# Low parts of the expert weights: by subtraction on GpSimd and VectorE in place of negation and an accumulating DMA

### Which function is being tuned?

```python
# 1. recurrence over the 256 positions of a sequence (numerator and denominator scans), k = layernorm(x), v = ctx
x = x + tanh(g_xattn) * wkv(time_decay, time_first, layernorm(x), ctx)
# 2. mixture of experts on the normalised rows, top 2 of 8
n = layernorm(x)
combine = scatter(top2(softmax(n @ gate_w.T)))            # T x 8
h = gelu(n @ wd[e].T + bd[e]) * combine[:, e]             # for each expert e
out = sum_e(h @ wu[e].T) + combine @ bu + gelu(n @ ws_d.T + bs_d) @ ws_u.T + bs_u
x = x + tanh(g_ffn) * out
```

### What was edited?

All accumulating DMAs and all negations go. ScalarE makes every high part, nine pieces of `wu` among them. Low parts are `raw - hi` by tensor_tensor in pieces of 384 (392) or 512 columns: sixteen on GpSimd (ten of `wd`, six of `wu`) and five on VectorE (two of `wd`, and the three of `wu` that it had). In the first tile TensorE waits piece by piece for `wd_lo`. `rs2` of tile 1 now stands on GpSimd behind three pieces of `wu`.

```diff
@@ TensorE, down_low @@
-                if t == 0:
-                    pe.wait_ge(wd_lo_done[g], 16)
                 for c in range(NC):
+                    if t == 0 and (g < NG - 1 or c < NC // 2):
+                        pe.wait_ge(wd_lo_done[g], c + 1)
+                    elif t == 0:
+                        pe.wait_ge(wd_lo_late, c - NC // 2 + 1)
@@ ScalarE, order @@
             norm_hi(0)
             down_high(2, 1)
-            down_negate(2, 0)
-            down_negate(2, 1)
             exp_k(2)
+            for i in range(PER_G):
+                up_high(i)
             reciprocals(1, 0)
...
             gelu(0, 2)
+            up_high(3)
             h_out(0, 0)
-            up_high(6)
+            up_high(4)
+            up_high(5)
             h_out(0, 1)
-            up_high(7)
-            up_high(8)
+            for i in range(6, NH):
+                up_high(i)
@@ VectorE @@
+            def down_low(c):
+                dve.wait_ge(wd_hi_done, 2 * NG)
+                V.tensor_tensor(wd_at(wd_lo, NG - 1, c), wd_at(wd_raw, NG - 1, c), wd_at(wd_hi, NG - 1, c).bitcast(F32),
+                                ALU.subtract).then_inc(wd_lo_late, 1)
...
             present(1, 1)
+            for c in range(NC // 2, NC):
+                down_low(c)
             routing(0)
@@ GpSimd @@
-            def down_negate(g):
...
-                Q.tensor_scalar(wd_lo[:, at], wd_hi[:, at].bitcast(F32), -1.0, None,
-                                ALU.mult).then_inc(wd_neg_done[g], 2)
-            def down_residue(g):
...
-                Q.dma_start(wd_lo[:, at], wd_raw[:, at], accum_op=ALU.add).then_inc(wd_lo_done[g], 16)
-            def up_split(g):
...
-                Q.tensor_copy(hi, raw).then_inc(wu_hi_done[g], PER_G)
-                pool.wait_ge(wu_hi_done[g], PER_G)
-                Q.tensor_scalar(lo, hi.bitcast(F32), -1.0, None, ALU.mult).then_inc(wu_neg_done, 1)
-                pool.wait_ge(wu_neg_done, g + 1)
-                Q.dma_start(lo, raw, accum_op=ALU.add).then_inc(wu_lo_done[g], 16)
+            def down_low(g, c):
+                pool.wait_ge(wd_hi_done, 2 * g + c // 2 + 1)
+                Q.tensor_tensor(wd_at(wd_lo, g, c), wd_at(wd_raw, g, c), wd_at(wd_hi, g, c).bitcast(F32),
+                                ALU.subtract).then_inc(wd_lo_done[g], 1)
+            def up_low(i):
+                pool.wait_ge(wu_hi_done, i + 1)
+                Q.tensor_tensor(wu_lo[:, i, :], wu_raw[:, i, :], wu_hi[:, i, :].bitcast(F32),
+                                ALU.subtract).then_inc(wu_lo_done[i // PER_G], 1)
@@ GpSimd, order @@
             rstd1(1)
-            down_negate(0)
-            down_residue(0)
+            for c in range(NC):
+                down_low(0, c)
             rstd2(0)
-            down_negate(1)
-            down_residue(1)
             rstd1(2)
-            down_residue(2)
+            for c in range(NC):
+                down_low(1, c)
             weigh_ctx(2)
-            up_split(0)
+            down_low(2, 0)
+            down_low(2, 1)
             pool.wait_ge(parts_zero, 1)
             pool.wait_ge(share0_done, 1)
+            up_low(0)
             share_parts(0)
-            up_split(1)
+            for i in range(1, PER_G):
+                up_low(i)
             rstd2(1)
+            for i in range(PER_G, PER_G * POOL_UP):
+                up_low(i)
             rstd1(3)
```

More of the change, by code:

```diff
@@ L23 @@
 KB = 64
-DMA_UP = 2
+POOL_UP = 2
 EPS = 1e-5
@@ L137, in build @@
         out_done = [sem(f"out_done{t}") for t in range(NT)]
-        wd_hi_done, wd_neg_done = sem("wd_hi_done"), [sem(f"wd_neg_done{g}") for g in range(NG)]
-        wu_hi_done, wu_neg_done = [sem(f"wu_hi_done{g}") for g in range(NG)], sem("wu_neg_done")
+        wd_hi_done, wd_lo_late = sem("wd_hi_done"), sem("wd_lo_late")
+        wu_hi_done = sem("wu_hi_done")
         wd_lo_done = [sem(f"wd_lo_done{g}") for g in range(NG)]
@@ L325, in up_first @@
                 if t == 0:
-                    pe.wait_ge(wu_hi_done[g], PER_G)
+                    pe.wait_ge(wu_hi_done, PER_G * (g + 1))
                 at = range(PER_G * g, PER_G * (g + 1))
@@ L337, in up_last @@
                 if t == 0:
-                    pe.wait_ge(wu_lo_done[g], 16 if g < DMA_UP else PER_G)
+                    pe.wait_ge(wu_lo_done[g], PER_G)
                 for i in range(PER_G * g, PER_G * (g + 1)):
@@ L474, in down_high @@
                                      ACT.Copy).then_inc(wd_hi_done, 1)
[L476 to L479, removed]
             def place_bias(k, half, ready):
@@ L487, in up_high @@
                 act.wait_ge(wu_in[i // PER_G], 16)
-                nc.scalar.activation(wu_hi[:, i, :], wu_raw[:, i, :], ACT.Copy).then_inc(wu_hi_done[i // PER_G], 1)
+                nc.scalar.activation(wu_hi[:, i, :], wu_raw[:, i, :], ACT.Copy).then_inc(wu_hi_done, 1)
             nc.scalar.preload_act_table_set(EXP_TANH)
@@ L697, in up_low @@
             def up_low(i):
-                dve.wait_ge(wu_hi_done[i // PER_G], i % PER_G + 1)
+                dve.wait_ge(wu_hi_done, i + 1)
                 V.tensor_tensor(wu_lo[:, i, :], wu_raw[:, i, :], wu_hi[:, i, :].bitcast(F32),
                                 ALU.subtract).then_inc(wu_lo_done[i // PER_G], 1)
+            def down_low(c):
+                dve.wait_ge(wd_hi_done, 2 * NG)
+                V.tensor_tensor(wd_at(wd_lo, NG - 1, c), wd_at(wd_raw, NG - 1, c), wd_at(wd_hi, NG - 1, c).bitcast(F32),
+                                ALU.subtract).then_inc(wd_lo_late, 1)
             def scale(t, g):
@@ L776, in _ @@
             merge1(3)
-            for i in range(PER_G * DMA_UP, NH):
+            for i in range(PER_G * POOL_UP, NH):
                 up_low(i)
@@ L858, in share_parts @@
                                 ALU.subtract).then_inc(parts_step, 1)
-            def down_negate(g):
-                at = slice(GROUP_AT[g], GROUP_AT[g] + NC * GROUP[g])
-                pool.wait_ge(wd_hi_done, 2 * g + 2)
-                Q.tensor_scalar(wd_lo[:, at], wd_hi[:, at].bitcast(F32), -1.0, None,
-                                ALU.mult).then_inc(wd_neg_done[g], 2)
-            def down_residue(g):
-                at = slice(GROUP_AT[g], GROUP_AT[g] + NC * GROUP[g])
-                pool.wait_ge(wd_neg_done[g], 2)
-                Q.dma_start(wd_lo[:, at], wd_raw[:, at], accum_op=ALU.add).then_inc(wd_lo_done[g], 16)
-            def up_split(g):
-                at = slice(PER_G * g, PER_G * (g + 1))
-                raw, hi, lo = (w[:, at, :].rearrange("p n c -> p (n c)") for w in (wu_raw, wu_hi, wu_lo))
-                pool.wait_ge(wu_in[g], 16)
-                Q.tensor_copy(hi, raw).then_inc(wu_hi_done[g], PER_G)
-                pool.wait_ge(wu_hi_done[g], PER_G)
-                Q.tensor_scalar(lo, hi.bitcast(F32), -1.0, None, ALU.mult).then_inc(wu_neg_done, 1)
-                pool.wait_ge(wu_neg_done, g + 1)
-                Q.dma_start(lo, raw, accum_op=ALU.add).then_inc(wu_lo_done[g], 16)
+            def down_low(g, c):
[6 more added lines that the diff above has]
+                                ALU.subtract).then_inc(wu_lo_done[i // PER_G], 1)
             Q.memset(mhalf[:, :], -0.5).then_inc(mhalf_done, 1)
```

### What does the profiler show before the change?

One profiled execution on the slowest core, in us unless ns is written; L12 is line 12 of the kernel. 1 busy time (PEld: TensorE's weight loads), 2 busy tenths in 40 slices (PEclk: granted clock), 3 DMA queues, 4 the chain that ended last, 5 costly groups with the idle time before them and its releaser, 6 DMA issues.

```text
span 112.4 us, 1350 instructions; the slowest of 8 cores (110.3 to 112.4 us)
## 1 busy us (share of the span) xinstructions
PE 86.7 (77%) x442; PEld 75.3 (67%) x442; DVE 78.9 (70%) x162; ACT 49.1 (44%) x95; POOL 36.9 (33%) x39
## 2 busy tenths in 40 slices
PE   0689920881797835981999999939998999999970
PEld 0669910771696725851879997728997888998850
DVE  5438999999888997815999594799496935445120
ACT  4586868140679111853361974602934130214200
POOL 3204029788549966985231010020002010010000
PEclk9999998555579996569599999999999999999997
DMA  3799999999999319106600200000200000200002
GB/s 71 141 295 304 290 319 349 332 288 270 210 209 212 74 35 210 38 0 140 140 0 0 93 6 0 0 0 0 93 0 0 6 0 0 93 3 0 0 0 93
DMA packets 3596, 12.12 MB, mean 108 GB/s; under 512 B 427, under 2 KB 582, under 8 KB 3590
## 3 DMA queue, kind: packets, MB, share of 16 engines
q1 hardware_dynamic: 2834, 8.09, 23.4%
q0 software_dynamic: 720, 3.95, 17.3%
q10 hardware_dynamic: 36, 0.01, 0.0%
HBM read 7.04 MB, written 1.05 MB: 72 GB/s over the span
## 4 chain that ended last, share of the span: by engine, by line
PE 29%; DVE 16%; POOL 7%; issue 5%; ACT 3%; DVEq 0%; POOLq 0%; ACTq 0%
PE up_ps L329 5%; PE up_ps L340 5%; PE up_ps L332 5%; POOL wu_lo L880 4%; PE down_ps L292 3%; PE down_ps L279 3%; PE down_ps L286 3%; PE hT_ps L304 2%; DVE wu_lo L699 2%; DVE nd L626 2%; POOL wu_hi L878 2%; DVE nd L617 1%; DVE act_h L709 1%; DVE h_lo L717 1%; DVE recip L638 1%
## 5 line engine op out<-in xcount | busy, mean ns | idle before, releaser
L332 PE MATMUL up_ps<-wu_hi,h_lo 128*128 128x512 f32 x36 | 11.8, 440 | 2.8 <-DVE h_lo L717 2.8
L213 PE MATMUL up_ps<-sm 128*128 128x128 f32 x70 | 10.6, 318 | 3.9 <-DMA sm<-smalls 3.9
L329 PE MATMUL up_ps<-wu_hi,h_hi 128*128 128x512 f32 x36 | 12.9, 471 | 0.0
L213 PEld LDWEIGHTS up_ps<-sm 128*128 128x128 f32 x70 | 10.2, 233 | 3.9 <-DMA sm<-smalls 3.9
L279 PE MATMUL down_ps<-wd_hi,n_hi 128*128 128x384 f32 (+1 forms) x48 | 11.7, 374 | 0.6 <-ACT n_hi L436 0.6
L292 PE MATMUL down_ps<-wd_lo,n_hi 128*128 128x384 f32 (+1 forms) x48 | 11.3, 347 | 1.0 <-DMA wd_lo<-wd_raw 1.0
L332 PEld LDWEIGHTS up_ps<-wu_hi,h_lo 128*128 128x128 f32 x36 | 7.4, 211 | 5.5 <-DVE h_lo L717 3.7
L286 PE MATMUL down_ps<-wd_hi,n_lo 128*128 128x384 f32 (+1 forms) x48 | 10.6, 343 | 0.0
L279 PEld LDWEIGHTS down_ps<-wd_hi,n_hi 128*128 128x128 f32 x48 | 9.6, 211 | 1.2 <-issue 0.9
L617 DVE TENSOR_TENSOR_SCAN nd<-decay_row,nd 128x516 f32<-128x516 f32 x8 | 10.2, 1272 | 0.2
L864 POOL TENSOR_SCALAR wd_lo<-wd_hi 128x1568 fp32r<-128x1568 f32 (+1 forms) x2 | 8.5, 4269 | 4.9 <-ACT wd_hi L473 4.9
(11 more groups left out here) (94 smaller groups left out, 176.1 us busy)
## 6 DMA issues: line engine op xcount, KB each, us to landing
wu_raw<-w_up SPq DMA_DIRECT2D x3, 768.0 KB, 16.6
wd_raw<-w_down SPq DMA_DIRECT2D x2, 768.0 KB, 12.3
wd_lo<-wd_raw POOLq DMA_DIRECT2D x2, 768.0 KB, 7.4
wu_lo<-wu_raw POOLq DMA_DIRECT2D x2, 768.0 KB, 5.7
xs<-x SPq DMA_DIRECT2D x4, 256.0 KB, 6.5
cv<-ctx SPq DMA_DIRECT2D x4, 256.0 KB, 9.3
out<-xs SPq DMA_DIRECT2D x4, 256.0 KB, 2.2
wd_raw<-w_down SPq DMA_DIRECT2D x1, 784.0 KB, 8.9
```

The lines of the kernel that those rows point to most:

```text
L213: nc.tensor.matmul(up_ps[:, 0:P], ident, ident, start=True, stop=True)
L329: nc.tensor.matmul(up_ps[:, :], h_hi[:, i, :], wu_hi[:, i, :], start=(i == 0), stop=False)
L332: nc.tensor.matmul(up_ps[:, :], h_lo[:, i, :], wu_hi[:, i, :], start=False, stop=False)
```

### How long did it take before?

| | value |
|---|---|
| time, median of 3 runs | 114.32 us (114.31 to 115.14) |
| the profiled execution's own time | 114.55 us |
| its span (slowest core, core 4) | 112.4 us |
| spans of the cores | 110.3 to 112.4 us |
| busy in the span: TensorE, VectorE, ScalarE, GpSimd | 86.7, 78.9, 49.1, 36.9 us |
| software DMA queue (the accumulating DMAs) | 720 packets, 3.95 MB |
| hardware DMA queue (all loads and stores) | 2834 packets, 8.09 MB |
| mean granted TensorE clock, core 4 | 0.888 |

### What happened to the run time?

Faster: a run takes 5.6% less time than it did.

The changed kernel takes 108.38 us (median of 4 runs, 107.88 to 108.83) against 114.73 us for the kernel before in the same series. The ratio is 0.944, 95% interval 0.9375 to 0.951: 6.35 us less. In a later series of 13 executions the kernel before had a median of 114.07 us, so the gain may be nearer to 5.7 us. In some executions of a kernel the cores of one die show a lower granted clock and the time is some per cent longer; times are compared here without them.

The account below looks back on a forecast made before the run. From about 16 to 57 us TensorE was taken to wait for VectorE, itself held by GpSimd. Gains of 11.3 us less 1.1, 0.8 and 0.5 make 8.9, plus perhaps 1: 104.8 us forecast, range 101.8 to 109.

Parts of the forecast that it names:

- the lead is kept: After 57 us TensorE is nearly always busy, so the time gained before then was forecast to last to the end.
- VectorE is held by GpSimd: From about 16 to 57 us, GpSimd negations of 4.08 and 4.11 us stretch tile 0's `normed` (4.32) and `first` (4.03).
- Waits for a GpSimd piece in flight, 0.8 us in all: VectorE's added waits for a GpSimd subtraction already running: at most 1.3 us each, 0.8 us lost in all.
- the 6.8 that the prediction's terms make: Tile 0: 3.8 us gained on `normed` and 3.8 on `first`, less 0.8 for waits on GpSimd pieces in flight.
- The way to a slower kernel: GpSimd's sixteen tensor_tensor pieces stop VectorE throughout: 18 us of holds for 9, late low parts, about 117 us; slower: chance 0.03.
- Up to 3.7 us: Tile 1's `normed` waited 3.66 us for `rs`, behind the second `wu` group's copy and negation on GpSimd; gain up to 3.7.
- Perhaps 1 us as DMA landings no longer end waits: Extra gain of perhaps 1 us while the weights are split, since no wait ends with a DMA landing any more.
- The added work: Two VectorE subtractions cost about 1.1 us; ScalarE's six more high parts, less two negations, put 0.5 us on the path.

### Why was the prediction right in direction and 3.6 us too low?

It forecast 104.8 us (101.8 to 109) from 114.3; the kernel took 108.38, inside the range and near its upper end. The gain was 6.35 us where 9.5 were forecast. (The terms of the forecast add up to 9.9 us; it does not say why its point allows 9.5.)

**The main cause of the measured outcome.** Work that GpSimd does on SBUF delays VectorE in two ways: as a hold, in which an instruction of VectorE lasts longer until GpSimd's is done, and as a queue in front of the reciprocal root `rs` that VectorE needs. The change removed the queue and did little for the sum of the holds. With only the negation in front of tile 1's `rs` moved to ScalarE, the kernel before took 109.66 us against 113.90, 4.2 us less, so this one place is worth two thirds of what the whole change brought. With only the two negations moved that had held `normed` and the gate's `first`, it took 110.85 us, 3.05 us less. With all four moved and every accumulating DMA left, it took 107.50 us, ratio 0.944, which is also the ratio of the change.

The changed kernel's own trace says the same. At the first scan of tile 2 (56.34 us before, 50.86 after) it leads by 5.5 us. On VectorE's timeline up to there, 3.7 us of it are the wait for `rs` that is gone, 1.4 us are shorter waits for TensorE and ScalarE, 0.9 us shorter holds, and 0.4 us was there before the first GpSimd piece; the two added subtractions take 1.1 us back. The rest is rounding and overlap of neighbouring rows. Behind it the lead is kept, as forecast: 6.0 us at the span's end.

**"VectorE is held by GpSimd": right.** With the negations elsewhere `normed` fell from 4.32 to 0.55 us and `first` from 4.03 to 0.23. With the accumulating DMAs narrowed to 32 columns, the negations whole, both kept their length and the time was unchanged (ratio 0.9988, 0.9966 to 1.0011).

The Trainium skill says the same in SBUF — State Buffer, section "Who interferes with whom": VectorE and GpSimd share a port pair that is an exclusive lock for the whole instruction, and a VectorE operation contends if it has two SBUF inputs (against a GpSimd instruction that reads SBUF) or runs in a two-port mode. The traces agree: beside GpSimd work, tensor_scalar from SBUF took 4.32 us, tensor_tensor with two SBUF inputs 1.06 in place of 0.41, while `h_lo`, with one input in PSUM, kept its 0.54 us. One row fits less well: in the kernel before, a quotient step that met the first negation took 3.35 us and ended 0.65 us before it, on every core. No run here explains it.

**"Waits for a GpSimd piece in flight, 0.8 us in all": the step that failed.** It took a hold to be a rare meeting of at most 1.3 us, because each piece is short. But sixteen pieces, 20.4 us in all and not 18, run almost back to back, and most VectorE operations on SBUF beside them meet one. Added up as length in the changed kernel less the plain length, from 27 us on: scan 0.8, `nm` 0.8, two `wd_lo` 1.0, `gap` 0.4, `first` 0.6, `both` 1.0, three `act_h` 1.1, `normed` 0.9, three `wu_lo` 1.4, together 8.0 us; four small operations of tile 0 before 18.3 us add 2.8 (0.6, 0.7, 0.7 and 0.8). That is 10.9 us of holds, 9.9 of them beside pieces and the 1.0 of `wd_lo` beside GpSimd's `cv` product.

In the kernel before it was 2.9 us for a quotient step, 3.8 for `normed`, 1.3 for `gap` and 3.8 for `first`, 11.8 us. The first and the third, with what ran beside them, and the two waits for TensorE that the change ended (VectorE, then GpSimd, core 4):

```profile
16.71 3.35 DVE L640 TENSOR_TENSOR nd<-nd,recip 128x256 f32<-128x256 f32 x1
...
34.14 0.17 DVE L676 COPY lg<-down_ps 128x8 f32<-128x8 f32 x1 [0.98 <-PE down_ps L258]
...
34.55 1.42 DVE L680 TENSOR_TENSOR gap<-top 128x1 f32<-128x1 f32 x1
...
45.28 0.75 DVE L646 SCALAR_TENSOR_TENSOR xs<-down_ps,tg,xs 128x512 f32<-128x512 f32 x1 [0.90 <-PE down_ps L246]
```

```profile
16.25 4.46 POOL L864 TENSOR_SCALAR wd_lo<-wd_hi 128x1568 fp32r<-128x1568 f32 x1 [4.87 <-ACT wd_hi L473]
...
34.50 1.46 POOL L878 CAST wu_hi<-wu_raw 128x1536 fp32r<-128x1536 f32 x1
```

So the change cut the holds by 0.9 us, not by the 6.8 that the prediction's terms make (7.6 less 0.8). With the pieces cut to 8 columns, all else kept except that TensorE read the high parts in place of the low ones, 9.9 us of holds went and the kernel took 97.99 us, 10.4 us less. The holds were worth about their whole length: VectorE led by 10.2 us already at the first scan of tile 2. TensorE's mean granted clock also rose, from 0.952 to 0.982 on the slowest cores; what that adds is not separated.

That a term more than ten times too small left the total only 3.6 us off is partly luck. The forecast had also left out 4.2 us of holds in the kernel before, on the quotient step and on `gap`, which ended with the change as well; the holds that came in their place are in the 10.9 us.

**The way to a slower kernel: right as a mechanism, wrong as a sum.** The prediction named GpSimd's tensor_tensor stopping VectorE for its whole length as what would make the kernel slower, at 117 us, because it set 18 us of holds against 9. The pieces do stop VectorE. But the operations that read PSUM were not lengthened, and the others only by what was left of the piece, which made 10.9 us in place of 11.8.

**"Up to 3.7 us" for the queue in front of `rs`: a little small.** Alone it brought 4.2 us. The forecast read the wait on the slowest core, 3.66 us; over the eight cores of the same execution it was 3.65 to 4.43 us, 4.05 in the mean. TensorE's mean granted clock on the slowest core was 0.904 to 0.924 in that series before and 0.917 to 0.936 with the negation moved; whether that added anything was not tested.

**"Perhaps 1 us as DMA landings no longer end waits": about right in size, not shown as a separate term.** In the kernel before, the landings ended waits of TensorE of 0.7 and 0.3 us, and VectorE waited 0.98 us for TensorE before the gate's `lg`; in the changed kernel these are gone. The landings matter more once the long holds are gone. With the holds of `normed` and `first` taken out, TensorE waited 4.4 and 1.0 us for the same landings, and four matmuls of 384 columns behind them took 1.5 us in place of 0.9. This is most of why 7.6 us of shorter operations gave back only 3.05. The changed kernel has no such waits, but it pays in holds: with all four negations on ScalarE and the DMAs left the time was as good, 107.50 us.

**The added work** was read rightly: two subtractions, about 0.55 us each without their holds (as an `act_h` product of the same width takes; the two themselves were never seen without one). VectorE's timeline has no wait for ScalarE's six more conversions.

### What carries over to other kernels?

Where GpSimd works on SBUF beside a VectorE that sets the time, price each GpSimd instruction as if VectorE's SBUF-only operations could not run beside it. Many short pieces spread nearly the same loss over many operations, where a few long ones put it on one. Look for the single small result that stands behind a long GpSimd instruction in its queue, since moving that instruction away was worth 4.2 us here, more than taking out the two longest holds together (3.05 us). And when a stall is taken out, ask what lands next: here it was a DMA that had been hidden behind the stall.

### What did the runs show of the hardware?

- Cutting a GpSimd tensor_tensor into pieces is not free when VectorE works on SBUF beside it: 1568 columns took 3.50 us in one instruction, and 4.47 us in four pieces (1.02 us for the first, 1.19 to 1.20 for the others), between which VectorE's operations got through one at a time.
- A negation (tensor_scalar, one input) of 1536 columns took GpSimd 4.08 to 4.11 us in the kernel before, a subtraction with two inputs of the same size 3.43 to 3.51 us with the pieces merged, and a cast 1.46 to 1.77 us. That the operation with two inputs is the quicker was not expected, and no run here explains it.
- An eight-column VectorE operation was held as long as a wide one: `first`, 0.23 us by itself, took 4.03 us.
- TensorE ran part of its work behind waits at the lower of its two levels (1.2 GHz in place of 2.4). Where it had stood idle 3.56 us for a held `normed`, the eight matmuls of 392 columns that followed took 2.92 us; with that hold gone and 0.78 us of idle time, 1.67 us. With all four negations moved the granted clock from 22 to 37 us was 0.51.
